# Another order of work on all five lists of a fused attention and expert kernel

## The diff under test

The order of nearly all lists of all engines is another one; every entry of before is there once, and the operations are the same. Five waits are written out that were not there: two on GpSimd ahead of `ksum_product`, one in `x1_norm`, one on VectorE ahead of the reciprocal, and one on TensorE in `qk_transpose`. Each waits for something that another wait already implied. Shown here are the first stage's lists of TensorE and VectorE, the middle pairs' lists of the same two, TensorE's list of stage 3, and the waits; the other lists are changed in the same manner.

```diff
 PE_FIRST = """project_q:0:0 project_q:0:1 project_q:1:0 project_q:1:1 project_q:2:0 project_q:2:1 values_keys:0:0
-    values_keys:0:1 project_q:3:0 fold_weights:0 project_q:3:1 values_keys:1:0 values_keys:1:1 sim_norms
-    values_keys:2:0 fold_weights:1 values_keys:2:1 turn_features values_keys:3:0 values_keys:3:1 fold_weights:2
-    turn_kv den fold_gw:0 fold_gw:1 turn_scaled key_sums fold_g"""
+    values_keys:0:1 fold_weights:0 project_q:3:0 project_q:3:1 sim_norms values_keys:1:0 values_keys:1:1
+    fold_weights:1 values_keys:2:0 turn_features values_keys:2:1 values_keys:3:0 values_keys:3:1
+    fold_weights:2 turn_kv den fold_gw:0 fold_gw:1 turn_scaled key_sums fold_g"""
...
-DVE_FIRST = """centre_wq split_near:0:0 wq_low split_near:0:1 stats_of:0:0 stats_of:0:1 split_near:1:0 moments:0 split_near:1:1
-    split_near:2:1 stats_of:1:0 stats_of:1:1 negatives:0:0 moments:1 negatives:0:1 features:0:0 stats_of:2:0
-    stats_of:2:1 features:0:1 moments:2 split_near:3:1 negatives:1:0 stats_of:3:0 sim_square negatives:1:1
-    stats_of:3:1 features:1:0 negatives:2:0 moments:3 features:1:1 negatives:2:1 features:2:0 sim_sum negatives:3:0
-    features:2:1 negatives:3:1 features:3:0 features:3:1 sim_split key_column masked_kv key_heads w2_low kvT_copy
-    den scaled_features gw_low:0 gw_low:1 f_low g_low"""
+DVE_FIRST = """centre_wq split_near:0:0 wq_low split_near:0:1 split_near:1:0 split_near:1:1 stats_of:0:0 stats_of:0:1
+    moments:0 split_near:2:1 stats_of:1:0 stats_of:1:1 negatives:0:0 moments:1 negatives:0:1 features:0:0
+    features:0:1 stats_of:2:0 stats_of:2:1 split_near:3:1 stats_of:3:0 moments:2 stats_of:3:1
+    negatives:1:0 sim_square negatives:1:1 moments:3 features:1:0 features:1:1 sim_sum negatives:2:0
+    negatives:2:1 features:2:0 features:2:1 negatives:3:0 negatives:3:1 features:3:0 features:3:1 w2_low
+    key_column masked_kv key_heads sim_split kvT_copy den scaled_features gw_low:0 gw_low:1 f_low g_low"""
...
-PE_PLAN = """hidden+2:0 hidden+2:1 qk_transpose-1 expert:2 expert:3 expert:4 message+2 expert:5 h2_transpose+1 expert:6
-    mlp+2:0 expert:7 mlp+2:1 expert:8 expert:9 expert:10 expert:11 expert+1:0 expert:12 f_transpose+3 expert+1:1
-    expert:13 expert:14 expert:15"""
+PE_PLAN = """hidden+2:0 expert:2 qk_transpose-1 hidden+2:1 expert:3 message+2 h2_transpose+1 mlp+2:0 mlp+2:1
+    expert:4 expert:5 expert:6 expert:7 expert:8 expert:9 expert:10 expert:11 expert+1:0 expert:12
+    f_transpose+3 expert+1:1 expert:13 expert:14 expert:15"""
...
-DVE_PLAN = """qk_low-1 hidden_low+2:0 combine:2 hidden_low+2:1 stats+2:0:0 stats+2:0:1 combine:3 aggr+2:0 combine:4 combine:5
-    combine:6 h2_low+1 combine:7 den+3:0 den+3:1 stats+2:1:0 stats+2:1:1 combine:8 den+3:2 aggr+2:1 centre+2:0
-    combine:9 centre+2:1 combine:10 combine:11 add+2:0 add+2:1 stats+2:2:0 stats+2:2:1 combine:12 logits+1 aggr+2:2
-    combine:13 f_low+3 router+1:1 router+1:2 combine:14 router+1:3 router+1:4 combine:15 router+1:5 router+1:6"""
+DVE_PLAN = """qk_low-1 hidden_low+2:0 hidden_low+2:1 combine:2 stats+2:0:0 stats+2:0:1 aggr+2:0 stats+2:1:0 stats+2:1:1
+    combine:3 combine:4 combine:5 den+3:0 den+3:1 aggr+2:1 combine:6 combine:7 h2_low+1 combine:8 centre+2:0 den+3:2
+    combine:9 combine:10 centre+2:1 add+2:0 combine:11 add+2:1 stats+2:2:0 stats+2:2:1 combine:12 logits+1 aggr+2:2
+    combine:13 f_low+3 router+1:1 router+1:2 combine:14 combine:15 router+1:3 router+1:4 router+1:5 router+1:6"""
...
             def ksum_product(b):
 
                 if b == 1:
-
+                    pool.wait_ge(first["base_steps"].sem, first["base_steps"].at(NB - 1))
                     pool.wait_ge(first["ks_copied"], 1)
                     pool.wait_ge(first["f_lo"], 1)
-                if b != 2:
-                    pool.wait_ge(f_transposed.sem, f_transposed.at(b - 2))
+
+                pool.wait_ge(*((first["g_done"], 1) if b == 2 else (f_transposed.sem, f_transposed.at(b - 2))))
                 pool.tensor_tensor(key_product(b), feat[:, part(b), :], t["ksum"][:, :].unsqueeze(1).to_broadcast([P, N, C]),
                                    ALU.mult).then_inc(prod_ready.sem, 1)
 
...
 
             def x1_norm(b):
 
-
+                pool.wait_ge(logit_ready.sem, logit_ready.at(b - 1))
                 pool.wait_ge(lg_ready.sem, lg_ready.at(b - 1))
                 pool.tensor_scalar(nrm[:, 0, :], mv[:, 2, :, 1], float(C), None, ALU.mult).then_inc(rn_steps.sem, 1)
...
                 if step == 2:
                     dve.wait_ge(z_steps.sem, z_steps.at(b - 1, 1))
+                    dve.wait_ge(fz_ready.sem, fz_ready.at(b - 2))
                     dve.reciprocal(z[:, :], dens[:, 1, :]).then_inc(z_steps.sem, 1)
...
             def qk_transpose(b):
-
+                pe.wait_ge(qk_lo_ready.sem, qk_lo_ready.at(b - 1))
                 pe.wait_ge(msg_normal.sem, msg_normal.at(min(b + 2, BLOCKS - 1)))
                 pe.wait_ge(combined.sem, combined.at(b))
                 for i in range(N):
...
-PE_ATTEND = """score:0 last_turn turn:0:0 score:1 turn:0:1 turn:0:2 value:0:0 score:2 turn:0:3 value:0:1 turn:0:4 turn:0:5
-    value:0:2 turn:0:6 value:0:3 score:3 turn:0:7 value:0:4 score:4 score:5 score:6 value:0:5 value:0:6 value:0:7
-    score:7 out:0:0 out:0:1 score:8 score:9 out:0:2 out:0:3 score:10 out:0:4 out:0:5 out:0:6 out:0:7 out:1:0 out:1:1
-    out:1:2 out:1:3 out:1:4 turn:1:0 out:1:5 turn:1:1 turn:1:2 out:1:6 turn:1:3 value:1:0 turn:1:4 value:1:1
-    value:1:2 turn:1:5 value:1:3 value:1:4 turn:1:6 turn:1:7 turn:1:8 value:1:5 out:1:7 turn:1:9 value:1:6 turn:1:10
-    value:1:7 turn:1:11 value:1:8 value:1:9 turn:1:12 value:1:10 value:1:11 turn:1:13 value:1:12 turn:1:14 turn:1:15
-    out:2:0 out:2:1 out:2:2 value:1:13 out:2:3 value:1:14 value:1:15 out:2:4 out:2:5 out:2:6 out:2:7 out:3:0 out:3:1
-    out:3:2 out:3:3 out:3:4 out:3:5 out:3:6 out:3:7"""
+PE_ATTEND = """score:0 last_turn turn:0:0 turn:0:1 turn:0:2 score:1 score:2 turn:0:3 value:0:0 turn:0:4 value:0:1 value:0:2
+    turn:0:5 score:3 turn:0:6 value:0:3 turn:0:7 value:0:4 value:0:5 value:0:6 value:0:7 score:4 score:5 score:6
+    out:0:0 out:0:1 out:0:2 out:0:3 score:7 score:8 out:0:4 out:0:5 score:9 score:10 out:0:6 out:0:7 out:1:0
+    out:1:1 out:1:2 out:1:3 out:1:4 turn:1:0 turn:1:1 out:1:5 out:1:6 turn:1:2 turn:1:3 value:1:0 turn:1:4
+    value:1:1 turn:1:5 value:1:2 value:1:3 turn:1:6 value:1:4 turn:1:7 turn:1:8 value:1:5 turn:1:9 value:1:6
+    value:1:7 turn:1:10 turn:1:11 value:1:8 value:1:9 turn:1:12 out:1:7 value:1:10 value:1:11 value:1:12
+    turn:1:13 turn:1:14 turn:1:15 out:2:0 out:2:1 out:2:2 value:1:13 out:2:3 out:2:4 out:2:5 value:1:14
+    value:1:15 out:2:6 out:2:7 out:3:0 out:3:1 out:3:2 out:3:3 out:3:4 out:3:5 out:3:6 out:3:7"""
```

More of the change, by code:

```diff
@@ L143 @@
-ACT_FIRST = """split_high:0:0 wq_high split_high:0:1 split_high:1:0 split_high:1:1 split_high:2:0 split_high:2:1
[L144 to L147, removed]
@@ L148 @@
-POOL_FIRST = """order_tables row_scales:0 split_low:2 base_scales:0 row_scales:1 split_low:3 base_scales:1 row_scales:2 triangle
-    row_scales:3 sim_norm bias_sum base_scales:2 key_diagonal:0 base_scales:3 key_diagonal:1 sigmoid"""
+    values_keys:0:1 fold_weights:0 project_q:3:0 project_q:3:1 sim_norms values_keys:1:0 values_keys:1:1
+    fold_weights:1 values_keys:2:0 turn_features values_keys:2:1 values_keys:3:0 values_keys:3:1
+    fold_weights:2 turn_kv den fold_gw:0 fold_gw:1 turn_scaled key_sums fold_g"""
@@ new lines @@
+ACT_FIRST = """split_high:0:0 wq_high split_high:0:1 split_high:1:0 split_high:1:1 split_high:2:0 split_high:2:1
+    scaled_queries:0:0 scaled_queries:0:1 exps:0:0 exps:0:1 split_high:3:0 split_high:3:1 scaled_queries:1:0
+    scaled_queries:1:1 base:0 fold_copy:0 exps:1:0 exps:1:1 scaled_queries:2:0 scaled_queries:2:1 exps:2:0
+    gate_exp exps:2:1 scaled_queries:3:0 scaled_queries:3:1 exps:3:0 exps:3:1 w2_high features_turned
+    high_weights:0 fold_copy:1 fold_copy:2 gw_high:0 gw_high:1 f_high key_sums g_high base:1"""
@@ L152, in stage1 @@
+POOL_FIRST = """order_tables row_scales:0 split_low:2 row_scales:1 split_low:3 base_scales:0 base_scales:1 row_scales:2
+    row_scales:3 triangle sim_norm sigmoid bias_sum base_scales:2 base_scales:3 key_diagonal:0 key_diagonal:1"""
 def stage1(nc, t, sems):
@@ L733, in stage1 @@
         t["first"] = dict(ks_copied=ks_copied, fold_lo=fold_lo, f_lo=f_lo, w2_split=w2_split, gate_dve=gate_dve,
-                          gate_pool=gate_pool, tables=tables, base_steps=base_steps, kvT_copied=kvT_copied, gw_done=gw_done)
+                          gate_pool=gate_pool, tables=tables, base_steps=base_steps, kvT_copied=kvT_copied, gw_done=gw_done, g_done=g_done)
         return dict(sync=sync, gpsimd=gpsimd, vector=vector, scalar=scalar, tensor=tensor)
[L744 to L747, removed]
@@ L748 @@
-PE_PLAN = """hidden+2:0 hidden+2:1 qk_transpose-1 expert:2 expert:3 expert:4 message+2 expert:5 h2_transpose+1 expert:6
```

(102 more changed lines are left out.)

## What the kernel has to compute

```python
def layer_1(x):                       # linear attention, then a two-layer perceptron
    q = x @ Wq                        # 8 heads of 32
    Q = K = elu(q) + 1
    V = q / L
    msg = Q @ (K.T @ V) / (Q @ K.sum() + ATTN_EPS) * L @ Wm   # per head
    x = x + layernorm(msg, g1, b1)
    return x + layernorm(relu(msg @ W1) @ W2, g2, b2)

def layer_2(x):                       # 8 experts of width 128, causal attention over all tokens
    logits = normed(x) @ normed(sim) - sigmoid(gates)
    m, w = routing(logits)            # mask (at least 2 experts) and softmax weights
    q, k, v = (sum_e(m[:, e] * (x @ proj[e])) for proj in (q_proj, k_proj, v_proj))
    a = softmax(causal(q @ k.T / sqrt(128))) @ v
    return sum_e(m[:, e] * w[:, e] * (a @ o_proj[e]))

x = x + layer_1(layernorm(x))         # x: 4 x 2048 x 256, float32
x = x + layer_2(layernorm(x))
```

## The kernel as it stood

| | value |
|---|---|
| median of 3 runs | 301.35 us (300.47 to 302.08) |
| the profiled execution's own time | 300.76 us |
| span of its slowest core (8 cores: 296.5 to 299.2) | 299.2 us |
| TensorE busy | 278.7 us (93%) |
| VectorE busy | 226.8 us (76%) |
| GpSimd busy | 168.3 us (56%) |
| ScalarE busy | 123.2 us (41%) |
| chain that ended last: TensorE | 76% |
| chain: issue | 6% |
| chain: GpSimd, VectorE | 5% each |
| chain: DMA | 3% |

### Profiler output for the unedited kernel

The page is one execution under the profiler, slowest core; times in us unless marked ns, Lnnn a source line. Parts: engine busy times, 40 slices in busy tenths (PEclk is TensorE's granted clock), DMA queues, the critical chain, the costliest instruction groups (busy, mean ns, idle before and its releaser), DMA issues.

```text
span 299.2 us, 7207 instructions; the slowest of 8 cores (296.5 to 299.2 us)
## 1 busy us (share of the span) xinstructions
PE 278.7 (93%) x1906; PEld 261.3 (87%) x1906; DVE 226.8 (76%) x617; ACT 123.2 (41%) x282; POOL 168.3 (56%) x316
## 2 busy tenths in 40 slices
PE   8579999889799999999999999999999998999992
PEld 7479869788799999999999999999989876799871
DVE  0489678897987696887787787688897697767664
ACT  2267955247244216315314214204132576655441
POOL 3087796688787766748647647437112117532173
PEclk9979999999999999999999999999999999999998
DMA  5999612000000000000000000000000000010101
GB/s 150 293 336 283 209 41 110 2 0 2 2 3 1 0 2 1 3 0 2 1 2 2 3 0 2 1 2 1 3 0 0 4 0 2 0 36 2 36 30 43
DMA packets 5270, 12.06 MB, mean 40 GB/s; under 512 B 752, under 2 KB 2416, under 8 KB 5104
## 3 DMA queue, kind: packets, MB, share of 16 engines
q1 hardware_dynamic: 5232, 11.61, 12.5%
HBM read 10.56 MB, written 1.05 MB: 39 GB/s over the span
## 4 chain that ended last, share of the span: by engine, by line
PE 76%; issue 6%; POOL 5%; DVE 5%; DMA 3%; ACT 2%; SPq 1%; POOLq 0%; DVEq 0%; ACTq 0%
PE b_X L106 32%; PE b_F L106 17%; PE c_S L106 7%; PE a_qp L106 3%; DMA x<-x_in 3%; PE a_kvp L634 2%; PE c_Y L106 2%; PE c_T L1910 2%; POOL x L1786 2%; PE b_X L1533 2%; PE b_X L1535 1%; PE c_T L106 1%; PE b_X L1534 1%; POOL b_rstd L1056 1%; PE a_misc L670 1%
## 5 line engine op out<-in xcount | busy, mean ns | idle before, releaser
L106 PE MATMUL b_X<-w_lo,b_h2T_hi 128*128 128x384 f32 x224 | 71.0, 317 | 0.3 <-DVE b_acc L1419 0.2
L106 PE MATMUL b_X<-w_hi,b_h2T_hi 128*128 128x384 f32 x224 | 69.1, 309 | 0.0
L106 PE MATMUL b_X<-w_hi,b_h2T_lo 128*128 128x384 f32 x224 | 68.8, 307 | 0.0
L1419 DVE SCALAR_TENSOR_TENSOR b_acc<-b_X,b_mask,b_acc 128x384 f32<-128x384 f32 x112 | 59.0, 543 | 11.1 <-PE b_X L106 6.7
L106 PEld LDWEIGHTS b_X<-w_lo,b_h2T_hi 128*128 128x128 f32 x224 | 42.1, 188 | 2.1 <-issue 2.0
L106 PEld LDWEIGHTS b_X<-w_hi,b_h2T_hi 128*128 128x128 f32 x224 | 42.2, 188 | 0.1
L106 PEld LDWEIGHTS b_X<-w_hi,b_h2T_lo 128*128 128x128 f32 x224 | 42.1, 188 | 0.0
L1786 POOL TENSOR_TENSOR x<-x,c_term 128x256 f32<-128x256 f32 x24 | 17.7, 737 | 22.0 <-ACT c_term L1826 19.6
L1054 POOL TENSOR_SCALAR b_ve<-b_mv 128x2 f32<-128x2 f32 x24 | 6.0, 250 | 29.3 <-DVE b_mv L1303 28.6
L1056 POOL TENSOR_TENSOR b_rstd<-b_ve,minus_half 128x2 f32<-128x2 f32 x24 | 17.9, 747 | 3.6
L1196 ACT ACTIVATE b_u<-x,b_negmur,b_rstd 128x256 f32<-128x256 f32 x14 | 7.7, 595 | 26.5 <-POOL b_negmur L1087 26.5
(11 more groups left out here) (296 smaller groups left out, 866.6 us busy)
## 6 DMA issues: line engine op xcount, KB each, us to landing
x<-x_in SPq DMA_DIRECT2D x3, 512.0 KB, 12.0
raw_early<-Wkvq SPq DMA_DIRECT2D x4, 384.0 KB, 15.8
w_raw<-Wkvq SPq DMA_DIRECT2D x4, 384.0 KB, 12.2
w_raw<-xT_in SPq DMA_DIRECT2D x2, 512.0 KB, 11.1
wo_raw<-Wo SPq DMA_DIRECT2D x1, 1024.0 KB, 5.6
out<-x SPq DMA_DIRECT2D x4, 256.0 KB, 2.5
a_xT<-xT_in SPq DMA_DIRECT2D x2, 256.0 KB, 5.2
a_xT<-xT_in SPq DMA_DIRECT2D x1, 512.0 KB, 8.3
```

The lines of the kernel that those rows point to most:

```text
L106: last = eng.matmul(out, a, b, start=(begin and i == 0), stop=(end and i == n - 1))
L1419: dve.scalar_tensor_tensor(out=acc[:, b % 2, i, 0:w], in0=expert_bank(k)[:, 0:w], scalar=mask[:, b % 2, i, e:e + 1], in1=acc[:, b % 2, i, ...
```

## On the chip

Change in run time: -1.2%.

The kernel after took 297.34 and 297.48 us against 301.35 us (300.47 to 302.08): ratio 0.9882, 95% interval 0.9848 to 0.9916. Three more of its executions (309.06 to 310.37 us) are left out, since one die ran at a lower clock in them, which happens to kernels of this kind whatever their code. Measured once more, the ratio came to 0.9878 (0.9823 to 0.9932).

A forecast was written before the change was run, and what follows sets the result against it. The prediction took TensorE to bound the kernel almost everywhere, with only its waits at the ends to be won. Sum: 301.35 - 1.5 - 1.0 - 0.3 + 0.2 = 298.75, say 298.8 us, range 296.0 to 301.8.

The forecast's parts named there:

- Stage 1: Low splits ahead of the statistics start the projection up to 3.27 us earlier; 1.5 us kept as won.
- The filling of stage 2: Around 60 to 80 us, TensorE idles 3.23 us beside VectorE at 17.50 of 20; 0.3 us may be won.
- Stage 3: A score waits 1.3 us for an earlier one's exponentials; four output steps put ahead of it win 1.0 us.
- The middle pairs: TensorE is busy 20.00 of 20 us there, so a new order can only lose; expected to hold.
- the stall of 0.6 us a pair: Rival: new stalls in five middle pairs, stage 1 gives nothing back, about 304 us; slower by over 0.5%: chance 0.14.
- The written-out waits: The waits newly written out in the change are already met and cost nothing.
- The end: Only two output steps, not four, between the last value product and outputs needing it: 0.2 us lost.

## Afterwards

### Why the prediction was right in sum and wrong in its terms

The measured cause: the new lists of stages 2 and 3 take idle time from TensorE, by all four engines' lists of a stage together; which engine's list carries it was not tried. With stage 1 in the old order and stages 2 and 3 in the new one the kernel took 297.83 us, with all of the change 297.50 us, and before it 300.69 us. From the first matmul of stage 2 to the first of stage 3 it took 190.7 us in place of 192.8, and from there to the end of the last 54.9 in place of 56.7 (means of 8 cores). The predicted 298.8 us lies 1.4 us above the 297.4 us measured. That it came so near is luck in part: 1.1 us too much won in stage 1 and 0.4 us too little lost at the end stand against 1.9 us too little won in stage 2 and 0.7 us too little in stage 3.

- **Stage 1, predicted 1.5 us won: wrong in size.** The step was that low splits ahead of the statistics start the projection up to 3.27 us earlier and that 1.5 us last. That number came from block 1 in the slowest core, which waited 4.2 us for its low split; the other seven waited 1.6 to 3.2 us. Block 1 does start earlier, at 13.5 us in place of 14.8 (medians of the cores). But block 2 waits for the scaled queries of block 0, whose scale comes through moments and GpSimd's power, and their scaling starts no earlier: at 16.4 us in place of 16.2 (medians). In the profiled core TensorE then waits 1.9 us for them. The low clock stayed as well: granted 0.89 from 15 to 30 us before and after. Over ten profiles the new order starts stage 2 about 0.4 us earlier, less than the spread between runs, and taking it out cost 0.33 us in the medians. A part of the gain is there where the clock did not fall in stage 1: 41.06 us (13 cores) in place of 41.77 (17 cores), 0.7 us. In cores with one fall nothing is left of it, 43.26 us against 43.01; there the fall began at a median of 19.0 us, in place of 15.5. That it costs more there because TensorE is then busy is likely, but was not isolated.
- **The filling of stage 2, predicted 0.3 us won: mis-sized, it was 1.9 us** (86.14 to 84.27), and 0.3 us more in its rest. The step that failed took a VectorE busy 17.50 of 20 us, from 60 to 80 us, for a bound that TensorE's idle time there must keep to: after the change VectorE is busy 17.75 of 20 us and TensorE 19.29 in place of 16.77. No single wait carries it: with the old lists and only VectorE's split moved up, TensorE's 1.6 us wait for that split went and 0.15 us was won, since others came. With only the lists of the first two of the eight pairs new, the kernel was slower (303.34 us against 300.38). With all lists of the stage new and no others it took 190.79 us for the stage in place of 192.84.
- **Stage 3, predicted 1.0 us won for the score that waited 1.3 us: right in kind, low in size.** The old list let the eighth score wait 1.3 us; the new one has four output steps ahead of it. With the new lists of stage 3 alone the stage took 55.16 us in place of 56.66, and the wait was gone.
- **The middle pairs, predicted unchanged: right.** Three of them took 22.58, 22.55 and 22.62 us in place of 22.54 each; the stall of 0.6 us a pair did not come.
- **The written-out waits, predicted free: wrong.** Two kernels with the waits and with the old stage 2 took 193.33 us for stage 2, in place of 192.84, and about 0.6 us was lost at the end too (below). Which of the five costs it, and whether it costs as much in the new order, was not tried.
- **The end, predicted 0.2 us lost for two output steps in place of four:** the pause there is 0.26 us in place of 0.19. Behind the last matmul about 0.6 us were lost, by another cause (5.96 us in place of 5.39).

Idle time is not all that a wait costs. In the kernel after (core 0, timeline of TensorE: start us, us, matmul, idle time before it and for what):

```profile
242.83 0.28 PE L106 MATMUL c_Y<-c_pT_hi,v_hi 128*128 128x256 f32 x1
242.95 0.28 PE L106 MATMUL c_Y<-c_pT_hi,v_lo 128*128 128x256 f32 x1
243.67 0.36 PE L106 MATMUL c_Y<-c_pT_lo,v_hi 128*128 128x256 f32 x1 [0.44 <-DVE c_pT_lo L1858]
```

Two matmuls that follow each other start 0.12 us apart, though each takes 0.28 us. The one after the wait starts 0.72 us behind its forerunner: 0.60 us more, of which the row shows 0.44. The other 0.16 us are the end of the forerunner, which the next one otherwise covers. The Trainium skill, TensorE: Matmul & The Clock Gate, section "Step-by-step: what each phase is for", says that a matmul's drain overlaps the fill of the next; the trace agrees, 0.28 us against 0.12. Counted in TensorE's timeline (breaks over 0.02 us), stages 2 and 3 had 19 breaks of 7.9 us before and 15 of 5.2 us after: 2.7 us of idle time and 4 x 0.16 = 0.6 us, so 3.3 of the 3.9 us won in the two profiled cores. The last 0.6 us I did not trace to rows.

### What to carry to other kernels

Where engines execute fixed lists, bringing forward an entry that TensorE waits for seldom wins the whole wait (here 0.15 us of 1.6, and 0.4 of a predicted 1.5): follow what the freed engine needs next, as here the scaled queries behind the low splits. Compare such orders stage by stage, cut at the same instruction in every core; the time of the slowest core showed 0.6 of the 2.05 us that the new lists of stage 2 won, since 0.6 us went at the end and the clock's falls differ between cores. And take lists of one stage over together, with both sides of every handover: half of a good order can be worse than none (303.34 us against 300.38).

### What the runs showed of the hardware that was not expected

**Written-out waits made the end longer.** VectorE's last add ends 2.5 us behind the last matmul in every kernel, and the span then ends 5.3 to 5.6 us behind it in the 16 cores of the two kernels without the waits, but 5.7 to 6.6 us in the 64 cores of the eight kernels with them (7232 instructions in place of 7207), also in the three whose stage 3 is wholly the old. In the last 3 us of the kernel after, core 0, the DMA queues and the store are:

```profile
q1 hardware_dynamic: 272, 0.26, 25.8%
q14 instruction: 1, 0.01, 1.1%
...
out<-x SPq DMA_DIRECT2D x1, 256.0 KB, 2.9
```

One more packet of instructions (22 in the span in place of 21 on that queue) is fetched beside the last store, which lands after 2.9 us in place of 2.7. Such a packet behind the last matmul is there in each of the 64 cores and in none of the 16. That the fetch delays the end fits all ten profiles; it was not isolated.

**The clock can fall in stage 2.** About 14 us into stage 2 the new lists have a wait of 1.24 us and one of 0.53 us, where the old ones have 0.83 and 0.29. A lower granted clock then showed in 8 of the 48 cores with the new lists there. Core 4 of the kernel after, 56 to 62 us:

```profile
56.00:62.00 6.00, 5.59 (x31) 5.45 (x32) 4.10 (x9) 1.09 (x2) 5.08 (x9) 0.72 0.00 0
```

The granted clock of 0.72 is a mixture of the two levels, 1.2 and 2.4 GHz. None of the 32 cores with the old lists showed it there. In this core stage 2 needed 20.03 us to its first expert, in the other seven of the kernel 18.64 to 18.66; before, all eight needed 18.90 to 18.92. After the longer wait of 2.4 us, in the kernel with only the lists of the first two pairs new, the clock fell in all eight cores. An order that waits less in all can still put a single wait where the clock falls behind it.
